# One place of x for both pairs of batch tiles, and gathers that do not pause between the pairs

## The chip, the cores and the metric

The kernel runs on one core of one Trainium2 chip. The metric is the device time of one execution in microseconds, the median of several; lower is better.

## What is computed

A recommendation model's forward pass for 512 samples. 26 sparse fields each pick one row of 64 numbers from a table of 6250 rows; all pairs of a sample's 26 rows are multiplied to a gram matrix, whose upper triangle (325 numbers) is taken; the 13 dense inputs, the 26 x 64 embedded numbers and the 325 inner products go through one layer of 2002 units with relu, and one output with a sigmoid.

```
sparse_embed = emb_tables[field_idx[None, :], x_sparse]      # 512 x 26 x 64
z = sparse_embed.reshape(B, N_FIELDS * K)
gram = jnp.einsum('bik,bjk->bij', sparse_embed, sparse_embed)
inner = gram[:, iu, ju]                                       # upper triangle
dnn_in = jnp.concatenate([x_dense, z, inner], axis=-1)        # 512 x 2002
h = jax.nn.relu(dnn_in @ w1 + b1)
out = jax.nn.sigmoid(h @ w2 + b2)
```

## The kernel before

**Tiles.** The batch is four tiles of 128 samples, worked as two pairs, (0, 1) and (2, 3). The inputs of the layer are 16 tiles of up to 128 rows: 13 tiles of embedded numbers ("z") and 3 tiles of inner products and dense inputs ("inner"). The z tiles come in groups, six groups of four fields (two tiles each) and one of two fields (one tile). The 2002 columns are worked in two halves of two chunks each. One "product" is one tile of x of one batch tile times one half of the weights: six matmuls, since x and w are each split into a rounded part and a rest (hi times hi, hi times lo, lo times hi), for two chunks (L1057 to L1063).

**The path of x.** POOL gathers the rows of a group by indirect DMA, one DMA for each 32 samples of four fields (L818 to L822), into a ring E of five places; a small memset and a wait on it stand between any two gathers. DVE transposes a group into T (or T6) (L927 to L942), the two-field group passes through two small copies on ACT and two on DVE into X24 (L844, L943). ACT casts to x_hi (L852 to L869), DVE subtracts to x_lo (L951 to L955), and PE uses both.

**Gram.** The same transposed fields are copied on ACT and DVE into ET, operands of the gram matmuls (L870, L956). There are eight gram rounds on PE of 64 small matmuls each (L1016 to L1038), four for the first pair and four for the second. After each round ACT and DVE copy the results to G; when a tile is complete, SP sends G into x_in, partly by way of DRAM (L780 to L802), and the inner tiles go through x_hi and x_lo as the z tiles did.

**Weights.** SP loads pieces (one tile, one half, 500 KB) into a ring w_raw of five places; ACT casts a piece to w_hi, DVE subtracts its two chunks to w_lo, both in rings of seven pieces. A w_raw place is free when w_lo of the piece five before it is done (L772), a w_hi place when PE is through with the piece seven before it (L842). Each piece serves two products, one for each tile of a pair; the second pair loads all weights again. The results gather in PSUM, and DVE drains them against w2 (L974 to L1001).

**What T, X24 and ET share in the kernel before.** T, T6, X24 and ET have room for one pair. Tile 2 takes the places of tile 0, and tile 3 those of tile 1. So a transpose of the second pair waits on DVE for the first pair's operand copies of that part (L932 to L935), the small copies likewise (L847, L946), and an operand copy of the second pair waits until the first pair's four gram rounds are over (L872, L958). x_hi and x_lo have columns for all 512 samples.

**The pause.** The gathers follow ARRIVALS: fourteen groups of the first pair, then the second pair's, group by group for tiles 2 and 3. Ahead of arrival 16, the first four-field group of the second pair, POOL waits until four gram rounds are done:

```
PAUSE, RESUME = 16, 4
...
if k >= ER:
    pool.wait_ge(turned, k - ER + 1)
if k == PAUSE:
    pool.wait_ge(gram_done, RESUME)
```

**The order of the work.** Each engine's instructions are in a fixed order, written when the program is built by make_orders (L214). It plays the work through with fixed durations: each operation is offered to an engine when what it needs is done, and each engine takes, of the operations that are ready, the one wanted first by PE. PE follows a list by hand (make_todo, L130), of which the planner may take a later step (up to six ahead) when the first one is not ready. The gathers' landing, with the pause, is part of this play (L265 to L281), so the orders of ACT, DVE, PE and SP depend on it. On the chip each engine keeps to its order, and waits for semaphores where the data is not there.

Of the kernel before, what the change touches and what calls it, by code (L numbers as in the profile page):

```python
# [13 lines left out]
P = 128  # L14
# [4 lines left out]
Q = 32  # L19
# [53 lines left out]
PAUSE, RESUME = 16, 4  # L73
# [140 lines left out]
def make_orders():  # L214
# [91 lines left out]
    def update():  # L306
# [28 lines left out]
        for k, (bt, g) in enumerate(ARRIVALS[:len(e_landed)]):  # L335
            if ("turn", k) in done or (k and ("turn", k - 1) not in done):
                continue
            free = all_done(et_ops(bt - 2, [part_of(g)])) if bt >= 2 else 0.0
            if free is not None:
                offer_once("dve", ("turn", k), max(e_landed[k], free + HOP))  # L340
        for bt in range(BT):
            for part, (a, b) in enumerate(ET_PARTS):
                at = all_done([("x_lo", bt, g) for g in range(a, b)])
                free = all_done([("gram", n) for b in SPLIT for n in gram_rounds(b)]) if bt >= 2 else 0.0
                if at is not None and free is not None:
                    for op in et_ops(bt, [part]):
                        for engine in ("act", "dve"):
                            offer_once(engine, op, max(at, free + HOP))
            if bt < 2 or ("moved", bt - 2) in done:
                moved = done.get(("moved", bt - 2), 0.0)  # L350
                for n in gram_rounds(bt):
                    if ("gram", n) in done:
                        for op in evac_ops(n, bt):
                            for engine in ("act", "dve"):
                                offer_once(engine, op, max(done["gram", n], moved) + HOP)
            at = all_done([op for n in gram_rounds(bt) for op in evac_ops(n, bt)])
            if at is not None and ("moved", bt) not in done:
                at = max(at, done.get(("moved", bt - 1), 0.0) - 5.0)
# [3 lines left out]
                for m, later in enumerate((3.4, 8.4, 8.6)):  # L362
                    offer_once("act", ("x_hi", bt, IN_KEY + m), at + later)
# [92 lines left out]
    def run(engine, op):  # L456
        begin = max(clock[engine], ready[engine].pop(op))
        other = "dve" if engine == "act" else "act"
        end = begin + length(engine, op)
        clock[engine] = end + 0.03  # L460
        orders[engine].append(op)
        kind = op[0]
        if kind in ("et", "evac"):
            ready[other].pop(op)
            done[op] = end
        elif kind == "x24":
            done[op + (engine,)] = end
            if op + (other,) in done:
                offer("act", ("x_hi", op[1], LAST), max(end, done[op + (other,)]) + HOP)
        elif kind == "park":  # L470
            done[op + (engine,)] = end
        elif kind == "turn":
            done[op] = end
            bt, g = ARRIVALS[op[1]]
            if g == LAST:
                offer("act", ("x24", bt), end + HOP)
                offer("dve", ("x24", bt), end + HOP)
            else:
                offer("act", ("x_hi", bt, g), end + HOP)
# [88 lines left out]

def drained_count(cell):
    return max(k for k, op in enumerate(DRAINS) if op[1] == cell) + 1  # L570
# [37 lines left out]
def build(nc, dense_t, idx, base, emb, w1, w2, b2, out, gram_dram):  # L608
    with ExitStack() as ctx:
# [85 lines left out]

        def x_group(bt, g):

            b = slice(bt * P, (bt + 1) * P)
            if g == LAST:
                return X24[:, bt % 2, :], x_hi[:, ZT - 1, b], x_lo[:, ZT - 1, b]  # L700
            return T[:, bt % 2, g], x_hi[:, 2 * g:2 * g + 2, b], x_lo[:, 2 * g:2 * g + 2, b]

        def x_inner(bt, m):

            b, rows = slice(bt * P, (bt + 1) * P), KROWS[ZT + m]
            return x_in[0:rows, bt, m, :], x_hi[0:rows, ZT + m, b], x_lo[0:rows, ZT + m, b]
# [5 lines left out]
        def x24_copy(bt, a, h):  # L712

            to = X24[64 * h:64 * h + 64, bt % 2, :].rearrange("k (j a s) -> k j a s", j=2, a=2)
            return to[:, :, a, :], T6[64 * a:64 * a + 64, bt % 2, :, h, :]

        def et_copy(bt, part, i, h, half):
# [4 lines left out]
            if half is None:  # L722
                to, s = ET[64 * r + Q * h:64 * r + Q * h + Q], slice(0, Q)
            else:
                to = ET[64 * half + Q * h:64 * half + Q * h + Q, GROUPS // 4 * r:GROUPS // 4 * (r + 1)]
                s = slice(Q // 2 * half, Q // 2 * (half + 1))
            if a == LAST:
                src = X24[64 * h + Q * i:64 * h + Q * i + Q, r, :].rearrange("k (j s) -> k j s", j=4)[:, :, s]
                return to[:, :, :, 4 * WIDE + i, :].rearrange("k s j v -> k j s v"), src.rearrange("k j (s v) -> k j s v", v=2)
            if b == a + 1:  # L730
                src = T[Q * i:Q * i + Q, r, a, h, :].rearrange("k (j s) -> k j s", j=4)[:, :, s]
                return to[:, :, :, 4 * a + i, :].rearrange("k s j v -> k j s v"), src.rearrange("k j (s v) -> k j s v", v=2)
            src = T[Q * i:Q * i + Q, r, a:b, h, :].rearrange("k g (j s) -> k g j s", j=4)[:, :, :, s]
# [3 lines left out]
        def gram_operand(bt, group):  # L737

            if bt in SPLIT:
                half, n = divmod(group, GROUPS // 2)  # L740
                return ET[64 * half:64 * half + 64, GROUPS // 4 * bt + n // 2, :, :, n % 2]
            return ET[64 * (bt % 2):64 * (bt % 2) + 64, group // 2, :, :, group % 2]

# [87 lines left out]
        def _(act):  # L831
# [5 lines left out]
            for op in ACT_OPS:  # L837
# [14 lines left out]
                if op[0] == "x_hi":  # L852
                    bt, g = op[1:]
                    if g >= IN_KEY:
# [47 lines left out]
        def _(dve):  # L902
# [15 lines left out]
            for op in DVE_OPS:  # L918
# [8 lines left out]
                if op[0] == "turn":  # L927
# [4 lines left out]
                    if bt >= 2 and g == LAST:  # L932
                        dve.wait_ge(x24_by_act, bt - 1)
                    elif bt >= 2:
                        dve.wait_ge(et_by_act, et_count("act", bt - 2, [part_of(g)]))  # L935
                    if g == LAST:
                        src = E[:, k % ER, 0:2, :].rearrange("p j (h c) -> p j h c", h=2)
                        nc.vector.transpose(T6[:, bt % 2], src).then_inc(turned, 1)
                    else:
                        src = E[:, k % ER].rearrange("p j (h c) -> p j h c", h=2)  # L940
                        to = T[:, bt % 2, g].rearrange("p h (j s) -> p j h s", j=4)
# [62 lines left out]
        def _(pe):  # L1004
# [6 lines left out]
            for step in PE_OPS:  # L1011
# [27 lines left out]
                if step[0] == "product":  # L1039
# [17 lines left out]
                    xh = x_hi[0:KROWS[t], t, bt * P:(bt + 1) * P]  # L1057
                    xl = x_lo[0:KROWS[t], t, bt * P:(bt + 1) * P]
# [79 lines left out]
```

## Time and profile before

| | |
|---|---|
| median of 3 runs | 215.84 us (215.67 to 219.81) |
| profiled execution, device time | 216.13 us |
| its span | 213.8 us |
| TensorE clock granted, mean over the span | 0.997 |
| PE busy | 200.1 us |
| DVE busy | 147.3 us |
| ACT busy | 130.1 us |
| POOL busy | 128.1 us |
| read from HBM | 37.71 MB |

The profile is of one execution. Engines: PE is TensorE's matmuls, PEld its weight loads, which overlap PE, DVE is VectorE, ACT ScalarE, POOL GpSimd, SP SyncE, which issues most DMAs. Times are in us from the start of the span unless marked ns. "L942" is line 942 of the kernel. Of an instruction the profile can say how long its engine stood idle before it, and what ended that. A POOL interval of a gather is its issue; the rows land later.

### The profile page before, as it was taken

Reading aid. Unit: us, or ns where it says so; the run is one execution under the profiler, and the core shown is the slowest. Engines: PE = TensorE matmul, PEld = TensorE weight load, DVE = VectorE, ACT = ScalarE, POOL = GpSimd, SP = SyncE. Lnnn points to the kernel's source line nnn. Section 1 sums busy time; section 2 is a strip of 40 time slices with the busy share of each in tenths; the row PEclk is TensorE's granted clock in tenths of the full one; section 3 lists DMA queues with packets and bytes.
Section 4 is the critical chain, followed back from the end, with each engine's and each line's share of the span. In section 5 each row is a group of like instructions: output and inputs, shape, how many; then the busy total and the mean of one; then the engine's idle time right before and its main releaser. Section 6 shows DMA issues by size and latency. Waiting matters only on the chain.

```text
span 213.8 us, 3900 instructions
## 1 busy us (share of the span) xinstructions
PE 200.1 (94%) x1340; PEld 160.7 (75%) x1340; DVE 147.3 (69%) x345; ACT 130.1 (61%) x258; POOL 128.1 (60%) x210
## 2 busy tenths in 40 slices
PE   8779998999898999999998999997999999999993
PEld 8646876887686788877886787785878888787882
DVE  3569348688818768779378986785788588673473
ACT  2656344698828849886448545985887577442201
POOL 5788887888788877128787887888888200000000
PEclk9999999999999999999999999999999999999998
DMA  5675999976575813335978676787985737023100
GB/s 159 211 201 194 291 341 342 320 245 233 163 267 123 293 38 78 77 66 150 312 265 223 170 213 179 209 255 248 303 260 175 221 106 214 23 39 59 32 0 0
DMA packets 15388, 39.00 MB, mean 182 GB/s; under 512 B 3881, under 2 KB 5281, under 8 KB 15369
## 3 DMA queue, kind: packets, MB, share of 16 engines
q1 hardware_dynamic: 11688, 35.27, 51.0%
q0 software_dynamic: 3328, 3.41, 8.1%
q8 instruction: 10, 0.16, 0.3%
q10 hardware_dynamic: 353, 0.08, 0.2%
q14 instruction: 9, 0.07, 0.1%
HBM read 37.71 MB, written 0.69 MB: 180 GB/s over the span
## 4 chain that ended last, share of the span: by engine, by line
PE 49%; POOL 28%; DMA 9%; issue 7%; DVE 4%; ACT 2%; POOLq 0%; DVEq 0%; ACTq 0%
PE slot L1062 44%; POOL E L819 25%; DMA E<-emb,row_idx 8%; PE slot L1035 4%; POOL pace L827 4%; DVE G L973 1%; ACT w_hi L843 1%; DMA x_idx<-idx 1%; DVE x_lo L955 1%; DVE slot L999 1%; DVE T L942 1%; ACT x_hi L869 0%; DVE w_lo L925 0%; ACT result L898 0%; DVE wrap L905 0%
## 5 line engine op out<-in xcount | busy, mean ns | idle before, releaser
L819 POOL DMA_INDIRECT E<-emb,row_idx x104 | 110.4, 1062 | 38.3 <-POOL pace L827 26.3
L1062 PE MATMUL slot<-w_hi,x_hi 128*128 128x500 f32 (+6 forms) x256 | 102.5, 401 | 8.9 <-DVE x_lo L955 7.5
L1062 PE MATMUL slot<-w_lo,x_hi 128*128 128x500 f32 (+6 forms) x256 | 99.9, 390 | 0.0
L1062 PE MATMUL slot<-w_hi,x_lo 128*128 128x500 f32 (+6 forms) x256 | 99.6, 389 | 0.0
L925 DVE TENSOR_TENSOR w_lo<-w_raw,w_hi 128x500 fp32r<-128x500 f32 (+6 forms) x128 | 80.2, 671 | 16.2 <-ACT w_hi L843 15.6
L843 ACT CAST w_hi<-w_raw 128x1000 fp32r<-128x1000 f32 (+6 forms) x64 | 65.4, 1029 | 25.5 <-DMA w_raw<-w 13.4
L1062 PEld LDWEIGHTS slot<-w_hi,x_hi 128*128 128x128 f32 (+3 forms) x256 | 48.2, 188 | 24.1 <-DVE x_lo L955 12.5
L1062 PEld LDWEIGHTS slot<-w_hi,x_lo 128*128 128x128 f32 (+3 forms) x256 | 48.3, 189 | 9.8
L1062 PEld LDWEIGHTS slot<-w_lo,x_hi 128*128 128x128 f32 (+3 forms) x256 | 48.5, 189 | 9.1 <-issue 0.2
L874 ACT COPY ET<-T 32x128 f32<-32x128 f32 (+4 forms) x90 | 32.5, 362 | 2.1
L942 DVE STREAM_TRANSPOSE T<-E 128x256 f32<-128x256 f32 x24 | 10.6, 443 | 19.5 <-DMA E<-emb,row_idx 19.4
L869 ACT CAST x_hi<-T 128x256 fp32r<-128x256 f32 x24 | 9.7, 405 | 19.9 <-DVE T L942 19.7
L827 POOL MEMSET pace<- 128x64 f32 x100 | 16.6, 166 | 0.1
L973 DVE COPY G<-slot 26x208 f32<-26x208 f32 x31 | 11.5, 370 | 5.4 <-PE slot L1035 4.4
L960 DVE COPY ET<-T 32x128 f32<-32x128 f32 (+3 forms) x54 | 13.7, 253 | 1.7
L887 ACT COPY G<-slot 26x208 f32<-26x208 f32 x33 | 10.7, 324 | 5.6 <-PE slot L1035 4.8
L999 DVE SCALAR_TENSOR_TENSOR slot<-slot,w_all 128x500 f32<-128x500 f32 (+1 forms) x16 | 10.7, 692 | 2.3 <-PE slot L1062 2.1
L955 DVE TENSOR_TENSOR x_lo<-T,x_hi 128x256 fp32r<-128x256 f32 x24 | 10.1, 421 | 2.7 <-ACT x_hi L869 2.5
L1035 PEld LDWEIGHTS slot<-ET 64*64 64x64 f32 x512 | 8.5, 135 | 3.4 <-issue 2.1
L1035 PE MATMUL slot<-ET 64*64 64x52 f32 x512 | 9.5, 221 | 0.5 <-DVE G L973 0.5
L861 ACT CAST x_hi<-x_in 117x128 fp32r<-117x128 f32 (+2 forms) x12 | 3.5, 298 | 9.6 <-DMA x_in<-G 4.9
L955 DVE TENSOR_TENSOR x_lo<-x_in,x_hi 117x128 fp32r<-117x128 f32 (+2 forms) x12 | 3.4, 289 | 8.3 <-ACT x_hi L861 8.2
(33 smaller groups left out, 47.6 us busy)
## 6 DMA issues: line engine op xcount, KB each, us to landing
w_raw<-w SPq DMA_DIRECT2D x32, 501.0 KB, 4.8
w_raw<-w SPq DMA_DIRECT2D x32, 500.0 KB, 4.5
E<-emb,row_idx POOLq DMA_INDIRECT x104, 3.9
w_all<-w SPq DMA_DIRECT2D x1, 1001.0 KB, 6.7
gram_dram<-G SPq DMA_DIRECT2D x8, 84.5 KB
x_in<-gram_dram SPq DMA_DIRECT2D x8, 42.0 KB
x_in<-G SPq DMA_DIRECT2D x4, 58.5 KB
x_in<-G SPq DMA_DIRECT2D x4, 19.5 KB
```

What stands on the lines that cost most here:

```text
L819: nc.gpsimd.indirect_dma_start(out=E[:, k % ER, j, :], out_offset=None, in_=emb_rows, in_offset=bass.IndirectOffsetOnAxis(ap=row_idx[:, at ...
L827: nc.gpsimd.memset(pace[:], 0.0).then_inc(paced, 1)
L843: nc.scalar.copy(w_parts(m)[0], w_source(m)).then_inc(w_hi_ready, 1)
L874: nc.scalar.copy(*et_copy(bt, part, i, h, half)).then_inc(et_by_act, 1)
L925: nc.vector.tensor_tensor(lo[:, cols], w_source(m)[:, cols], hi[:, cols].bitcast(F32), ALU.subtract)\
L942: nc.vector.transpose(to, src).then_inc(turned, 1)
L955: nc.vector.tensor_tensor(lo, src, hi.bitcast(F32), ALU.subtract).then_inc(x_split, 1)
L960: nc.vector.tensor_copy(*et_copy(bt, part, i, h, half)).then_inc(et_by_dve, 1)
L973: nc.vector.tensor_copy(gram_place(bt % 2, s, rnd), gram_view(bt, s, b)).then_inc(g_copied_dve, 1)
L999: nc.vector.scalar_tensor_tensor(out=acc, in0=acc, scalar=0.0, in1=w2_all[:, at:at + width], op0=ALU.max, op1=ALU.mult, accum_out=parts[:, ...
L1035: last = nc.tensor.matmul(slot[AUX[bt]][64 * c:64 * c + 64, at:at + 2 * FIELDS], e.rearrange("k s f -> k (s f)"), e[:, :, 0:FIELDS], start ...
L1062: last = nc.tensor.matmul(slot[s][:, q * BANK:q * BANK + CHUNKS[h][q][1]], x, w[:, cols], start=(first and m == 0), stop=(end and m == 2))
```

## The change

Both pairs use the same columns of x_hi and x_lo: tile 2 takes those of tile 0, tile 3 those of tile 1 (two times 256 instead of 512 columns each, 32 KB less on each partition). In return T, T6 and X24 get places for all four tiles, and ET for both pairs (30 KB more). The waits for the old sharing go: those of the second pair's transposes, small copies and operand copies. A wait for the new sharing comes: ACT's x_hi of the second pair waits until the first pair's products that read this group's columns are done. POOL's wait at arrival 16 goes. POOL clears the pad rows of ET with one memset for each pair. The planner knows all of it: it plays the gathers without the pause, and offers an x_hi when its columns are free.

```diff
@@ -70,7 +70,6 @@
-PAUSE, RESUME = 16, 4
@@ -271,10 +270,6 @@
-            if k == PAUSE:
-                if ("gram", RESUME - 1) not in done:
-                    return
-                pool_at = max(pool_at, done["gram", RESUME - 1] + HOP)
@@ -289,6 +284,12 @@
+    def x_free(bt, tiles):
+
+        if bt < 2:
+            return 0.0
+        return all_done([("p", "product", PIECE["A", t, h], b) for t in tiles for h in (0, 1) for b in (0, 1)])
@@ -335,17 +336,22 @@
-            free = all_done(et_ops(bt - 2, [part_of(g)])) if bt >= 2 else 0.0
-            if free is not None:
-                offer_once("dve", ("turn", k), max(e_landed[k], free + HOP))
+            offer_once("dve", ("turn", k), e_landed[k])
+        for bt, g in [(bt, g) for bt in range(BT) for g in range(GROUPS_Z)]:
+            if g == LAST:
+                turned = all_done([("x24", bt, e) for e in ("act", "dve")])
+            else:
+                turned = done.get(("turn", ARRIVALS.index((bt, g))))
+            free = x_free(bt, GROUP_TILES[g])
+            if turned is not None and free is not None:
+                offer_once("act", ("x_hi", bt, g), max(turned, free) + HOP)
...
-                free = all_done([("gram", n) for b in SPLIT for n in gram_rounds(b)]) if bt >= 2 else 0.0
-                if at is not None and free is not None:
+                if at is not None:
                     for op in et_ops(bt, [part]):
                         for engine in ("act", "dve"):
-                            offer_once(engine, op, max(at, free + HOP))
+                            offer_once(engine, op, at)
@@ -566,6 +570,12 @@
+def replaced_count(g):
+
+    tiles = GROUP_TILES[g] if g < GROUPS_Z else [ZT + g - IN_KEY]
+    return max(released_count(PIECE["A", t, h]) for t in tiles for h in (0, 1))
@@ -621,14 +631,14 @@
-        T = sb("T", [P, 2, WIDE, 2, P], F32)
-        T6 = sb("T6", [P, 2, 2, 2, Q], F32)
-        X24 = sb("X24", [P, 2, P], F32)
-        ET = sb("ET", [P, GROUPS // 2, 4, Q, 2], F32)
+        T = sb("T", [P, BT, WIDE, 2, P], F32)
+        T6 = sb("T6", [P, BT, 2, 2, Q], F32)
+        X24 = sb("X24", [P, BT, P], F32)
+        ET = sb("ET", [P, 2, GROUPS // 2, 4, Q, 2], F32)
...
-        x_hi = sb("x_hi", [P, NT, BATCH], F32R)
-        x_lo = sb("x_lo", [P, NT, BATCH], F32R)
+        x_hi = sb("x_hi", [P, NT, 2 * P], F32R)
+        x_lo = sb("x_lo", [P, NT, 2 * P], F32R)
@@ -693,16 +703,19 @@
+        def x_cols(bt):
+            return slice(bt % 2 * P, (bt % 2 + 1) * P)
@@ -807,14 +820,13 @@
-            nc.gpsimd.memset(ET[:, :, :, FIELDS:Q, :], 0.0).then_inc(et_pad_ready, 1)
+            for pair in (0, 1):
+                nc.gpsimd.memset(ET[:, pair, :, :, FIELDS:Q, :], 0.0).then_inc(et_pad_ready, 1)
...
-                if k == PAUSE:
-                    pool.wait_ge(gram_done, RESUME)
@@ -844,13 +856,13 @@
-                    if bt >= 2:
-                        act.wait_ge(et_by_dve, et_count("dve", bt - 2, [part_of(LAST)]))
...
                     bt, g = op[1:]
+                    if bt >= 2:
+                        act.wait_ge(piece_done, replaced_count(g))
@@ -869,8 +881,6 @@
-                    if bt >= 2:
-                        act.wait_ge(gram_done, last_round(SPLIT[-1]) + 1)
@@ -929,22 +939,16 @@
-                    if bt >= 2 and g == LAST:
-                        dve.wait_ge(x24_by_act, bt - 1)
-                    elif bt >= 2:
-                        dve.wait_ge(et_by_act, et_count("act", bt - 2, [part_of(g)]))
...
-                    if bt >= 2:
-                        dve.wait_ge(et_by_act, et_count("act", bt - 2, [part_of(LAST)]))
...
-                    if bt >= 2:
-                        dve.wait_ge(gram_done, last_round(SPLIT[-1]) + 1)
@@ -1017,7 +1019,7 @@
-                        pe.wait_ge(et_pad_ready, 1)
+                        pe.wait_ge(et_pad_ready, 2)
```

The rest of the diff replaces the indices of these tiles (bt % 2 by bt in T, T6 and X24, the pair's index in ET, x_cols in x_hi and x_lo), and moves the planner's offer of x_hi for the inner tiles into the same form, with its wait for free columns.

## Rows read from the trace of the kernel before

**Rows 1.** The page, part 1: busy us, share of the span, instructions.

```profile
PE 200.1 (94%) x1340; PEld 160.7 (75%) x1340; DVE 147.3 (69%) x345; ACT 130.1 (61%) x258; POOL 128.1 (60%) x210
```

**Rows 2.** The chain that ended last, in order of time: start us, us, what.

```profile
92.96 1.21 PE slot L1035 x64
...
94.96 0.95 POOL E L819
...
159.53 15.28 PE slot L1062 x66
...
186.97 22.86 PE slot L1062 x99
```

**Rows 3.** The timeline of POOL around the pause; in brackets the idle time before.

```profile
85.09 0.95 POOL L819 DMA_INDIRECT E<-emb,row_idx  x1 [0.27 <-POOL pace L827]
...
94.96 0.95 POOL L819 DMA_INDIRECT E<-emb,row_idx  x1 [8.75 <-PE slot L1035]
...
96.35 0.95 POOL L819 DMA_INDIRECT E<-emb,row_idx  x1 [0.27 <-POOL pace L827]
```

**Rows 4.** The timeline of PE: its four stops from 112 to 160 us.

```profile
116.28 0.39 PE L1062 MATMUL slot<-w_hi,x_lo 128*128 128x500 f32 x1
117.98 0.49 PE L1062 MATMUL slot<-w_hi,x_hi 128*128 128x500 f32 x1 [1.30 <-DVE x_lo L955]
118.31 0.39 PE L1062 MATMUL slot<-w_lo,x_hi 128*128 128x500 f32 x1
...
132.90 0.39 PE L1062 MATMUL slot<-w_hi,x_lo 128*128 128x500 f32 x1
134.00 0.50 PE L1062 MATMUL slot<-w_hi,x_hi 128*128 128x500 f32 x1 [0.71 <-DVE x_lo L955]
...
146.16 0.40 PE L1062 MATMUL slot<-w_hi,x_lo 128*128 128x500 f32 x1
148.07 0.50 PE L1062 MATMUL slot<-w_hi,x_hi 128*128 128x500 f32 x1 [1.52 <-DVE x_lo L955]
...
158.89 0.38 PE L1062 MATMUL slot<-w_hi,x_lo 128*128 128x500 f32 x1
159.53 0.49 PE L1062 MATMUL slot<-w_hi,x_hi 128*128 128x500 f32 x1 [0.25 <-DVE x_lo L955]
```

**Rows 5.** The waits from 112 to 160 us: total us, times, longest us.

```profile
DVE T L942 <- DMA E<-emb,row_idx: 8.1, 5, 2.9
...
PE slot L1062 <- DVE x_lo L955: 3.8, 4, 1.5
...
ACT w_hi L843 <- PE slot L1062: 1.2, 3, 0.6
```

**Rows 6.** Busy us by stretch: PE, PEld, DVE, ACT, POOL, clock, DMA share, GB/s.

```profile
86.00:95.00 9.00, 8.75 (x156) 7.03 (x155) 6.62 (x21) 7.44 (x19) 0.25 (x3) 1.00 0.26 49
```

**Rows 7.** All gathers (line L819): duration ns min/median/max, and issue to landing.

```profile
L819 POOL DMA_INDIRECT E<-emb,row_idx x104: 944/952/1529, 3.4 to 165.9; - x104
...
DMA to landing us min/median/max: 2.4/3.9/6.4
```

**Rows 8.** The timeline of POOL at the start.

```profile
0.88 0.74 POOL L810 MEMSET ET<- 128x768 f32 x1
3.37 1.09 POOL L819 DMA_INDIRECT E<-emb,row_idx  x1 [1.75 <-DVE row_idx L912]
```

**Rows 9.** The timeline of DVE among the first pair's inner tiles.

```profile
98.57 1.26 DVE L925 TENSOR_TENSOR w_lo<-w_raw,w_hi 117x500 fp32r<-117x500 f32 x2
...
104.13 0.45 DVE L942 STREAM_TRANSPOSE T<-E 128x256 f32<-128x256 f32 x1 [1.56 <-DMA E<-emb,row_idx]
```

**Rows 10.** The timeline of PE among the first pair's inner tiles.

```profile
97.31 0.49 PE L1062 MATMUL slot<-w_hi,x_hi 123*128 123x502 f32 x1 [0.23 <-DVE x_lo L955]
...
100.17 0.39 PE L1062 MATMUL slot<-w_hi,x_hi 117*128 117x500 f32 x1
```

**Rows 11.** The timeline of ACT ahead of the stop at 117.98 us.

```profile
116.38 1.03 ACT L843 CAST w_hi<-w_raw 128x1000 fp32r<-128x1000 f32 x1 [0.50 <-DMA w_raw<-w]
```

More of the change, by code:

```diff
@@ L361, in update @@
                 sp_events.append((at + 4.0, ("fetch", bt)))
-                for m, later in enumerate((3.4, 8.4, 8.6)):
-                    offer_once("act", ("x_hi", bt, IN_KEY + m), at + later)
+            for m, later in enumerate((3.4, 8.4, 8.6)):
+                free = x_free(bt, [ZT + m])
+                if ("moved", bt) in done and free is not None:
+                    offer_once("act", ("x_hi", bt, IN_KEY + m), max(done["moved", bt] - 8.8 + later, free + HOP))
         for c, steps in cells.items():
@@ L467, in run @@
             done[op + (engine,)] = end
-            if op + (other,) in done:
-                offer("act", ("x_hi", op[1], LAST), max(end, done[op + (other,)]) + HOP)
         elif kind == "park":
@@ L477, in run @@
                 offer("dve", ("x24", bt), end + HOP)
-            else:
-                offer("act", ("x_hi", bt, g), end + HOP)
         elif kind == "x_hi":
@@ L694, in w_parts @@
             return (w_hi[0:KROWS[t], m % HL, 0:HALF_W[h]], w_lo[0:KROWS[t], m % HL, 0:HALF_W[h]])
+        def x_cols(bt):
+            return slice(bt % 2 * P, (bt % 2 + 1) * P)
         def x_group(bt, g):
-            b = slice(bt * P, (bt + 1) * P)
+            b = x_cols(bt)
             if g == LAST:
-                return X24[:, bt % 2, :], x_hi[:, ZT - 1, b], x_lo[:, ZT - 1, b]
-            return T[:, bt % 2, g], x_hi[:, 2 * g:2 * g + 2, b], x_lo[:, 2 * g:2 * g + 2, b]
+                return X24[:, bt, :], x_hi[:, ZT - 1, b], x_lo[:, ZT - 1, b]
+            return T[:, bt, g], x_hi[:, 2 * g:2 * g + 2, b], x_lo[:, 2 * g:2 * g + 2, b]
         def x_inner(bt, m):
-            b, rows = slice(bt * P, (bt + 1) * P), KROWS[ZT + m]
+            b, rows = x_cols(bt), KROWS[ZT + m]
             return x_in[0:rows, bt, m, :], x_hi[0:rows, ZT + m, b], x_lo[0:rows, ZT + m, b]
@@ L712, in x24_copy @@
         def x24_copy(bt, a, h):
-            to = X24[64 * h:64 * h + 64, bt % 2, :].rearrange("k (j a s) -> k j a s", j=2, a=2)
-            return to[:, :, a, :], T6[64 * a:64 * a + 64, bt % 2, :, h, :]
+            to = X24[64 * h:64 * h + 64, bt, :].rearrange("k (j a s) -> k j a s", j=2, a=2)
+            return to[:, :, a, :], T6[64 * a:64 * a + 64, bt, :, h, :]
         def et_copy(bt, part, i, h, half):
@@ L722, in et_copy @@
             if half is None:
-                to, s = ET[64 * r + Q * h:64 * r + Q * h + Q], slice(0, Q)
+                to, s = ET[64 * r + Q * h:64 * r + Q * h + Q, 1], slice(0, Q)
             else:
-                to = ET[64 * half + Q * h:64 * half + Q * h + Q, GROUPS // 4 * r:GROUPS // 4 * (r + 1)]
+                to = ET[64 * half + Q * h:64 * half + Q * h + Q, 0, GROUPS // 4 * r:GROUPS // 4 * (r + 1)]
                 s = slice(Q // 2 * half, Q // 2 * (half + 1))
             if a == LAST:
-                src = X24[64 * h + Q * i:64 * h + Q * i + Q, r, :].rearrange("k (j s) -> k j s", j=4)[:, :, s]
+                src = X24[64 * h + Q * i:64 * h + Q * i + Q, bt, :].rearrange("k (j s) -> k j s", j=4)[:, :, s]
                 return to[:, :, :, 4 * WIDE + i, :].rearrange("k s j v -> k j s v"), src.rearrange("k j (s v) -> k j s v", v=2)
             if b == a + 1:
-                src = T[Q * i:Q * i + Q, r, a, h, :].rearrange("k (j s) -> k j s", j=4)[:, :, s]
+                src = T[Q * i:Q * i + Q, bt, a, h, :].rearrange("k (j s) -> k j s", j=4)[:, :, s]
                 return to[:, :, :, 4 * a + i, :].rearrange("k s j v -> k j s v"), src.rearrange("k j (s v) -> k j s v", v=2)
-            src = T[Q * i:Q * i + Q, r, a:b, h, :].rearrange("k g (j s) -> k g j s", j=4)[:, :, :, s]
+            src = T[Q * i:Q * i + Q, bt, a:b, h, :].rearrange("k g (j s) -> k g j s", j=4)[:, :, :, s]
             at = to[:, :, :, 4 * a:4 * b, :].rearrange("k s j (g i) v -> k g j s i v", i=4)
@@ L740, in gram_operand @@
                 half, n = divmod(group, GROUPS // 2)
-                return ET[64 * half:64 * half + 64, GROUPS // 4 * bt + n // 2, :, :, n % 2]
-            return ET[64 * (bt % 2):64 * (bt % 2) + 64, group // 2, :, :, group % 2]
+                return ET[64 * half:64 * half + 64, 0, GROUPS // 4 * bt + n // 2, :, :, n % 2]
+            return ET[64 * (bt % 2):64 * (bt % 2) + 64, 1, group // 2, :, :, group % 2]
         def gram_view(bt, s, bank):
@@ L931, in _ @@
                     dve.wait_ge(e_landed[k % ER], landed[k % ER])
-                    if bt >= 2 and g == LAST:
-                        dve.wait_ge(x24_by_act, bt - 1)
-                    elif bt >= 2:
-                        dve.wait_ge(et_by_act, et_count("act", bt - 2, [part_of(g)]))
                     if g == LAST:
                         src = E[:, k % ER, 0:2, :].rearrange("p j (h c) -> p j h c", h=2)
-                        nc.vector.transpose(T6[:, bt % 2], src).then_inc(turned, 1)
+                        nc.vector.transpose(T6[:, bt], src).then_inc(turned, 1)
                     else:
                         src = E[:, k % ER].rearrange("p j (h c) -> p j h c", h=2)
-                        to = T[:, bt % 2, g].rearrange("p h (j s) -> p j h s", j=4)
+                        to = T[:, bt, g].rearrange("p h (j s) -> p j h s", j=4)
                         nc.vector.transpose(to, src).then_inc(turned, 1)
@@ L1056, in _ @@
                     hi, lo = w_parts(RANK[n])
-                    xh = x_hi[0:KROWS[t], t, bt * P:(bt + 1) * P]
-                    xl = x_lo[0:KROWS[t], t, bt * P:(bt + 1) * P]
+                    xh = x_hi[0:KROWS[t], t, x_cols(bt)]
+                    xl = x_lo[0:KROWS[t], t, x_cols(bt)]
                     for q, cols in enumerate(CHUNK_COLS[h]):
```

## The prediction

> **What bounds the kernel now.** I read the page's busy shares first: PE is busy 94% of the span and no other engine over 69%, its own weight load apart [rows 1]. So time can only come out of the few microseconds in which PE does not run, and the question is which of them the change touches. Then the chain that ended last, in order of time: it leaves PE after the fourth gram round at 94.17 us, runs along POOL's gathers from 94.96, and comes back to PE for good only at 159.53 [rows 2]. Between these two moments the end is set by when the second pair's gathers land, though PE looks nearly full. POOL's timeline shows how that stretch begins: the gather at 94.96 sat idle for 8.75 us behind a PE gram round, where its neighbours have 0.27 us before them [rows 3]. That is the pause.
>
> What the late gathers cost PE is read from its own timeline. Inside a run one matmul starts 0.23 us after the last (66 in 15.28 us [rows 2]). Four times it starts later, each time for x_lo [rows 4]: 117.98 - 116.28 = 1.70, 134.00 - 132.90 = 1.10, 148.07 - 146.16 = 1.91, 159.53 - 158.89 = 0.64. Less 0.23 each that is 1.47 + 0.87 + 1.68 + 0.41 = 4.43 us. After such a stop the second matmul follows after 0.33 instead of 0.23 (118.31 [rows 4]): four times 0.10 more, 4.83 us in all. The waits of this stretch agree: PE waited for x_lo four times and for nothing else, and DVE's transposes stood 8.1 us for gathered rows [rows 5]. Near the end PE is not held up: the last 99 matmuls, from 186.97, run through in 22.86 us [rows 2].
>
> **The change part by part.**
>
> *The pause goes.* The next gather can issue 8.75 - 0.27 = 8.48 us earlier, at 86.48. One gather costs 96.35 - 94.96 = 1.39 us of POOL [rows 3]. Number, order and ring stay, so all 48 remaining gathers shift by about 8.48 us. The stretch into which the first of them move is quiet: POOL is busy 0.25 of 9 us there, and the DMA engines are at 0.26 [rows 6]. At the last stop PE would come 4.83 us earlier and its data 8.48, so 3.65 us of lead remain where there was none; at the three stops before, more. All four stops go: -4.83 us. The bounds: no gain at all if the data is late for another reason, no more than 4.83, as no other stop hangs on these gathers.
>
> Here a rule bears. The trace has gathers between 0.94 and 1.53 us of POOL, median 0.95 [rows 7]. The Trainium skill (SBUF — State Buffer, "Who interferes with whom") says that a VectorE copy in a two-port mode holds, for its whole length, a port pair that it shares with GpSimd, and that GpSimd, which writes these gathers' descriptors, fully blocks meanwhile. The gathers moved forward would run beside DVE's operand copies of the second tile; by the rule each of the six that fit into the old pause could be stretched, and by the spread of the rows that is 6 x 0.58 = 3.5 us. The lead at the last stop would shrink from 3.65 to 0.2 us. The rows lean against the full price, since their median is at their minimum.
>
> *The second pair gets its own T, T6, X24 and ET; waits go.* Its transposes no longer wait for the first pair's operand copies, nor its operand copies for the fourth round. In the trace the transposes waited for DMA alone [rows 5], so this by itself removes nothing: 0.
>
> *x_hi and x_lo at half width.* The same casts and subtracts of the same shapes go to other columns: 0. But ACT's x_hi of the second pair now waits until the first pair's products of those tiles are over. Queued behind it on ACT are the w_hi casts, behind them w_lo on DVE and, through w_lo, the weight loads on SP. Both pairs use the groups in the same order. The first pair's last z product stands right behind the fourth gram round, at some 94 us; that group's second-pair rows arrive last of all, and the stop at 159.53 is still for an earlier group [rows 2]. The inner tiles' x of the second pair comes after gram rounds that start after 159.53 + 15.28 = 174.8. The wait costs 0. Were that cover gone, w_hi would stop behind it, and PE would live on the ring of seven pieces; that the ring is full shows in ACT's waits for PE, three in this stretch, 1.2 us in all [rows 5].
>
> *A second memset of pad rows on POOL*, the twin of the first (0.74 us): it ends at 0.88 + 2 x 0.74 = 2.36, and the first gather starts at 3.37 after 1.75 idle microseconds for DVE's indices [rows 8]. Cost 0; without that cover 0.74.
>
> *What is moved.* The planner that writes the order for DVE, ACT, PE and SP sees the gathers earlier and puts the second pair's first transposes among the inner tiles' work, between some 94 and 104 us. DVE has little room there: the subtract for one inner piece ends at 98.57 + 1.26 = 99.83 [rows 9], and PE starts on it at 100.17 [rows 10], a lead of 0.34. A transpose (0.45 [rows 9]) ahead of it costs 0.45 - 0.34 = 0.11; two of them 0.56. If the transpose is reached before its rows have landed, DVE stands still with all behind it. The fourth gather of that group issues at 86.48 + 3 x 1.39 = 90.65 and lands 2.4 to 6.4 us later (median 3.9 [rows 7]): 93.1 to 97.1. DVE's copies of the fourth gram round can start at 94.17, so the worst wait is 2.9 us and the worst cost 2.9 + 0.45 - 0.34 = 3.0. At the other end it costs 0, or gains: a new order could remove PE's own inner stop at 97.31, 0.23 idle and 0.26 more, as each stop above costs beyond its idle time, about 0.5 [rows 10]. I take 0.2, near the 0.11, because at the median landing, 94.6, the rows are there before DVE has done the gram copies.
>
> *Weights.* With the stops gone PE wants pieces up to 4.83 us earlier. ACT is held by a full ring in this stretch and PE waited for no weight [rows 5]: 0. Late by as much as the whole shift, they would give back 4.83.
>
> *The end.* The second pair's gram rounds, their copies, the SP transfers behind them and the inner products hang on PE's own order and shift with it: 0.
>
> **Sum.** 216.13 (the profiled execution, span 213.8) - 4.83 + 0.2 = 211.5. The median of the runs, 215.84, is 0.29 lower: 211.2 there.
>
> **The rivals.**
>
> A, the forecast: 211.2. With no cost for the moved transposes it is 211.0, with the inner stop gone too 210.5, and with 0.9 for them 211.9; runs differ by some 0.3. Chance 0.64.
>
> B, a stop stays. The first, because there it is order and not arrival: before 117.98 the x_hi of the fourth tile stands on ACT behind a w_hi cast of 1.03 us that had itself waited 0.50 for its weights [rows 11]. Against it: the transposes' waits on DVE before it go, and the planner orders anew. Then 211.2 + 1.57 = 212.8. Chance 0.15. Or the last, 0.51 us, if gathers are stretched until the lead is gone: 211.7. The Trainium skill's rule above would do that. Chance 0.05.
>
> C, slower: an in-order wait on DVE. PE's wait for gathers in the z phase is replaced by DVE's wait for them in the inner phase. One group stopped at its worst costs 3.0 and gives 214.0 (0.06). If the next group, 4 x 1.39 later, is stopped as badly, 6.0 is lost against 4.83 gained: 215.84 + 1.2 = 217.0 (0.05). It turns slower from about 5 us of standstill in sum. For it: the transpose at 104.13 did wait 1.56 us [rows 9]. Against it: the DMA engines are quiet where the first group would land [rows 6].
>
> D, the change does not do what it says: the gathers leave early, but the ring of five places holds them again, as a place is free only when its transpose has run. Then POOL pauses later instead and the time stays at 215.8. Against it: the first group's place is wanted by the sixth, at 86.48 + 20 x 1.39 = 114.3, ten microseconds after even the old place of that transpose, 104.13 [rows 9]. Chance 0.05.
>
> **How the numbers follow.** About 2% (4.3 us) is what a measurement of this kernel can tell from no change; faster by that means under 211.5. A reaches it in some seven of ten: 0.64 x 0.72 = 0.46. Slower by 2% means over 220.2, beyond C's 217.0: 0.03. The rest, 0.51, lies within. The range goes from 210.2, A's lower end with the runs' spread, to 215.6: it takes in A, B and C's first case and leaves out C's second, D and a little below.
>
> **What would show it.** Right: the idle of 8.75 us on POOL and the four stops of rows 4 are gone, and the second pair's transposes find their rows there, or wait while PE runs. B: a stop of about 1.6 us near 116 us with the small copies or x_hi just ahead of it. C: a transpose standing on DVE for DMA between 94 and 104 us, and stops of PE in the inner tiles. D: POOL idle for a transpose. The prediction is wrong if PE stops elsewhere for as long as it stopped here.

## The result, and the profile after

The changed kernel takes 214.46 us (median; 212.87 to 217.42) and the kernel before, timed in turn with it, 216.08 us. The ratio is 0.9939 (95% interval 0.9913 to 0.9965): 0.6% faster, where 2.1% was forecast. Of the 4.6 us between 215.84 and 211.2, the medians show 1.6 in this comparison and 2.5 in a second one (run 1 below). A ratio leaves out a kernel's slower executions (over 1.5% above its fastest), which the medians contain; run 3's profiled execution is one of them, and the means below go without it.

The profiled execution took 215.05 us, its span 212.9. On the page, part 1, PE is busy longer than before in a span that is 0.9 us shorter [rows 1].

```profile
PE 201.9 (95%) x1340; PEld 163.3 (77%) x1340; DVE 147.2 (69%) x344; ACT 130.0 (61%) x259; POOL 129.1 (61%) x211
```

The timeline of POOL, from 88 to 91 us, then at its start:

```profile
88.07 0.95 POOL L831 DMA_INDIRECT E<-emb,row_idx  x1 [0.27 <-POOL pace L839]
89.45 0.95 POOL L831 DMA_INDIRECT E<-emb,row_idx  x1 [0.27 <-POOL pace L839]
90.84 0.95 POOL L831 DMA_INDIRECT E<-emb,row_idx  x1 [0.27 <-DVE T L944]
...
0.87 1.42 POOL L824 MEMSET ET<- 128x768 f32 x2
3.23 1.09 POOL L831 DMA_INDIRECT E<-emb,row_idx  x1 [0.94 <-DVE row_idx L922]
```

The pause of 8.75 us is gone [rows 3]. The two memsets still end before the indices are there: 0.94 us idle are left [rows 8].

The timeline of PE, where its first stop was [rows 4], and the waits from 112 to 160 us, where there were four [rows 5]:

```profile
118.40 0.39 PE L1064 MATMUL slot<-w_hi,x_lo 128*128 128x500 f32 x1
120.09 0.49 PE L1064 MATMUL slot<-w_hi,x_hi 128*128 128x500 f32 x1 [1.30 <-DVE x_lo L959]
```

```profile
ACT w_hi L855 <- DMA w_raw<-w: 7.2, 8, 1.8
...
ACT w_hi L855 <- PE slot L1064: 3.4, 6, 1.0
DVE T L948 <- DMA E<-emb,row_idx: 2.3, 2, 1.2
...
PE slot L1064 <- DVE x_lo L959: 1.3, 1, 1.3
```

One wait of PE for x_lo is left of four, and it is the first: 120.09 - 118.40 - 0.23 = 1.46 us, as long as before (1.47). DVE waits 2.3 us for gathered rows instead of 8.1. The other three stops are gone.

A new loss stands earlier. The gram rounds of 91 to 97 us, in the timelines of PE, DVE and ACT after the change:

```profile
91.56 1.19 PE L1037 MATMUL slot<-ET 64*64 64x52 f32 x64
94.84 1.18 PE L1037 MATMUL slot<-ET 64*64 64x52 f32 x64 [0.53 <-DVE G L975]
99.43 0.51 PE L1064 MATMUL slot<-w_hi,x_hi 123*128 123x502 f32 x1 [0.47 <-DVE x_lo L959]
...
93.12 1.58 DVE L975 COPY G<-slot 26x208 f32<-26x208 f32 x4 [1.39 <-PE slot L1037]
96.31 0.76 DVE L975 COPY G<-slot 26x208 f32<-26x208 f32 x2 [0.70 <-PE slot L1037]
...
93.12 1.37 ACT L897 COPY G<-slot 26x208 f32<-26x208 f32 x4 [1.17 <-PE slot L1037]
96.31 1.38 ACT L897 COPY G<-slot 26x208 f32<-26x208 f32 x4 [0.57 <-PE slot L1037]
```

and of PE and DVE before it:

```profile
89.98 1.18 PE L1035 MATMUL slot<-ET 64*64 64x52 f32 x64
92.96 1.18 PE L1035 MATMUL slot<-ET 64*64 64x52 f32 x64 [0.25 <-DVE G L973]
...
91.23 1.58 DVE L973 COPY G<-slot 26x208 f32<-26x208 f32 x4 [1.09 <-PE slot L1035]
94.20 0.36 DVE L973 COPY G<-slot 26x208 f32<-26x208 f32 x1 [0.47 <-PE slot L1035]
```

The copies to G start 93.12 - 91.56 = 1.56 and 96.31 - 94.84 = 1.47 us after the first matmul of their round; before it was 91.23 - 89.98 = 1.25 and 1.24. So the fourth round, which waits for the third's copies, starts 0.28 us later (idle 0.53 instead of 0.25), and the inner tiles, whose rows come from the fourth round's copies, 0.24 later (idle 0.47 instead of 0.23 [rows 10]). ACT's copies start at the same two moments as DVE's. So it is not DVE that is late: the word that the round is done reaches both engines late.

To compare kernels I split each profiled execution at two points of PE's timeline: the start of the product behind the fourth gram round ("head" up to there) and the start of the last product ("tail" between them).

| profiled executions | head, us | tail, us |
|---|---|---|
| with the pause: before; runs 5, 8 | 94.07; 93.60, 93.69 (mean 93.79) | 114.89; 114.63, 114.94 (mean 114.82) |
| with the pause: run 3, in no mean | 94.85 | 116.64 |
| without: after; runs 1, 2 | 95.95; 94.78, 94.07 (mean 94.93) | 111.85; 112.37, 112.53 (mean 112.25) |
| without, and x_hi moved: runs 4, 6 | 95.44, 94.49 | 110.10, 110.41 |

In the first pair of traces the head costs 95.95 - 94.07 = 1.88 and the tail gains 3.04. Between the means the head costs 1.1 and the tail gains 2.6.

### The profile page after: what moved, and what is told of

Its sections match the earlier page's. It is cut to its first block, busy times and chain, and to the rows that moved or that the text cites. A ratio compares the mean times of both kernels' runs of the same rounds, so it can differ in the third digit from the quotient of the medians.

```text
span 212.9 us, 3901 instructions
## 1 busy us (share of the span) xinstructions
PE 201.9 (95%) x1340; PEld 163.3 (77%) x1340; DVE 147.2 (69%) x344; ACT 130.0 (61%) x259; POOL 129.1 (61%) x211
## 4 chain that ended last, share of the span: by engine, by line
PE 68%; POOL 9%; DVE 8%; DMA 8%; issue 4%; ACT 2%; DVEq 0%; ACTq 0%; POOLq 0%
PE slot L1064 63%; POOL E L831 8%; PE slot L1037 5%; DMA w_raw<-w 4%; DMA E<-emb,row_idx 3%; DVE w_lo L935 3%; DVE G L975 2%; DVE slot L1001 1%; DVE x_lo L959 1%; ACT w_hi L855 1%; POOL pace L839 1%; DMA x_idx<-idx 1%; ACT x_hi L881 1%; DVE T L948 0%; DVE X L953 0%
## 5 line engine op out<-in xcount | busy, mean ns | idle before, releaser
L831 POOL DMA_INDIRECT E<-emb,row_idx x104 | 110.8, 1066 | 29.0 <-POOL pace L839 26.3
L962 DVE COPY ET<-T 32x128 f32<-32x128 f32 (+4 forms) x54 | 14.2, 263 | 1.7
L1009 PE MATMUL slot<-ones 128*128 128x128 f32 x50 | 8.6, 354 | 1.0 <-POOL ones L822 1.0
```

Of the source, the lines that this page charges most:

```text
L831: nc.gpsimd.indirect_dma_start(out=E[:, k % ER, j, :], out_offset=None, in_=emb_rows, in_offset=bass.IndirectOffsetOnAxis(ap=row_idx[:, at ...
L962: nc.vector.tensor_copy(*et_copy(bt, part, i, h, half)).then_inc(et_by_dve, 1)
```

## The experiments

Times are medians; each ratio is against the kernel before in the same comparison.

**Run 1, the changed kernel again.** No edit.

> The changed kernel once more, unaltered, for a second trace and its spread. My theory now: the stop of PE ahead of the first product of tile 3 (120.09 us in the first trace, 1.5 us) is order on ACT and stands again; the three later stops of the kernel before do not. From the first product of the last z tile after the fourth gram round to the last product it should again take some 3 us less than before (before 114.9, first trace 111.9). Rival: what was lost ahead of 96 us in the first trace (1.9 us against before, with a stop of 2.1 us at 33 us and a lower granted clock behind it) is the change's own cost; then it is here again. By my theory it is chance and is here smaller or absent.

213.71 us against 216.26, ratio 0.9884 (0.9828 to 0.994). The first stop is there again, with 1.78 us; the three others are gone again. The head is 94.78, so most of the 1.88 us of the first trace does not return; the part at the gram rounds does (copies 1.48 and 1.59 us after the rounds' starts).

**Run 2, the pause alone taken out of the kernel before.** Memory stays shared; the arrival named does not exist.

```diff
-PAUSE, RESUME = 16, 4
+PAUSE, RESUME = 99, 4
```

> The kernel before with the pause alone taken out, in POOL's program and in the planner; one pair's places for T, T6, X24 and ET as before. All four orders are those of the changed kernel. If the pause is what the gain hangs on, and the own places add nothing, this is as fast as the changed kernel, 0.990 to 0.996 of before. Rival: the transposes now wait on DVE for the first pair's copies, in which case DVE stands between 95 and 105 us and the ratio is 0.997 or more.

213.17 us, 0.9871 (0.9818 to 0.9924): as much as the change as a whole. The orders of all engines come out the same as in the changed kernel, and the waits for the shared places do not bind. First stop 1.66 us, the later three gone; PE's waits from 112 to 160 us:

```profile
PE slot L1062 <- DVE x_lo L955: 1.5, 1, 1.5
```

**Run 3, the own places, with the pause.**

```diff
+PAUSE, RESUME = 16, 4
...
+            if k == PAUSE:
+                if ("gram", RESUME - 1) not in done:
+                    return
+                pool_at = max(pool_at, done["gram", RESUME - 1] + HOP)
...
+                if k == PAUSE:
+                    pool.wait_ge(gram_done, RESUME)
```

> The changed kernel with the pause put back, in POOL's program and in the planner; own places for the second pair, x of half width, second memset stay. All four orders are those of the kernel before. If memory and memset cost and give nothing, 0.998 to 1.002 of before, with all four stops back and the idle of 8.7 us on POOL. Rival: the new layout or the memset costs 1 to 1.5 us ahead of 96 us; then the ratio is 1.004 or more.

216.09 us, 0.9956 (0.9912 to 1.0). The waits from 112 to 165 us:

```profile
DVE T L955 <- DMA E<-emb,row_idx: 10.8, 6, 3.4
PE slot L1071 <- DVE x_lo L966: 5.5, 4, 2.0
```

All four stops are back. The places by themselves bring nothing that can be told from no change.

**Run 4, the order on ACT.** In the changed kernel, the fourth tile's last x_hi goes ahead of the operand copies and the weight cast in front of it.

```diff
+_a = ORDERS["act"]
+_a.remove(("x_hi", 3, LAST))
+_a.insert(_a.index(("et", 2, 0, 0, 0, None)), ("x_hi", 3, LAST))
```

> The changed kernel with one instruction moved in ACT's order: x_hi of tile 3's two-field group goes ahead of four operand copies and the w_hi cast that follow it now. Order theory: the stop of PE at 120 us (1.46 + 0.10) goes, since its small copies end at 116.6 and PE wants the product at 118.6; the ratio falls by about 0.007 against the changed kernel, to 0.984 to 0.989 of before. Rival: the drain of the slot or the weights behind it are what comes last; then the stop stays, or moves to one of the next products, and the time is that of the changed kernel.

212.49 us, 0.9815 (0.977 to 0.9859). The timeline of ACT in the changed kernel, around the stop:

```profile
115.63 1.03 ACT L855 CAST w_hi<-w_raw 128x1002 fp32r<-128x1002 f32 x1 [1.30 <-DMA w_raw<-w]
116.57 1.28 ACT L884 COPY ET<-X 32x128 f32<-32x128 f32 x4
118.44 1.03 ACT L855 CAST w_hi<-w_raw 128x1000 fp32r<-128x1000 f32 x1 [0.59 <-DMA w_raw<-w]
119.37 0.29 ACT L881 CAST x_hi<-X 128x128 fp32r<-128x128 f32 x1
```

and of run 4, ACT first, then PE:

```profile
114.89 1.03 ACT L858 CAST w_hi<-w_raw 128x1002 fp32r<-128x1002 f32 x1 [1.22 <-DMA w_raw<-w]
116.06 0.30 ACT L884 CAST x_hi<-X 128x128 fp32r<-128x128 f32 x1
116.27 1.30 ACT L887 COPY ET<-X 32x128 f32<-32x128 f32 x4
118.28 1.03 ACT L858 CAST w_hi<-w_raw 128x1000 fp32r<-128x1000 f32 x1 [0.72 <-DMA w_raw<-w]
...
117.74 0.39 PE L1067 MATMUL slot<-w_hi,x_lo 128*128 128x500 f32 x1
117.96 0.39 PE L1067 MATMUL slot<-w_hi,x_hi 128*128 128x500 f32 x1
```

In the changed kernel x_hi stood behind four operand copies and a cast that waited for its weights. Moved ahead of both, it runs 3.3 us earlier, and PE goes on after 0.22 us. What the copies and the cast cost apart was not run. The six executions of run 4 took 211.81 to 213.27 us, those of run 1, in the same comparison, 213.11 to 216.75.

**Run 5, other work on POOL in the pause.** Run 3 with six memsets of 0.68 us (a gather takes 0.95), each with its small one, in place of the idle time; a single run.

```diff
+                if k == PAUSE:
+                    for n in range(6):
+                        nc.gpsimd.memset(busy[:], 0.0).then_inc(busied, 1)
+                        ...
+                    pool.wait_ge(gram_done, RESUME)
```

> Own places, half-width x and the pause, as in the run with the pause put back, but POOL clears a scratch tile twelve times in the pause (six large and six small memsets, each with a wait) and then waits for the fourth gram round as before. In the traces with the pause the copies behind the third and fourth gram round start 1.23 to 1.25 us after the round's first matmul; without it 1.31 to 1.94. If POOL's own work or its semaphores cause that delay, it is here at least 1.4 again, and PE's stop ahead of the fourth round over 0.4. If the gathers' transfers cause it, both are as with the pause (1.25 and 0.25).

214.72 us. The timeline where the third round starts:

```profile
89.51 1.18 PE L1051 MATMUL slot<-ET 64*64 64x52 f32 x64
89.60 0.68 POOL L839 MEMSET busy<- 128x700 f32 x1
90.76 0.37 DVE L989 COPY G<-slot 26x208 f32<-26x208 f32 x1 [1.00 <-PE slot L1051]
```

The copy starts after 1.25 us, as with an idle POOL. So it is not POOL's being busy, with memsets at least, that delays the copies. The memsets ended before the fourth round, so that round tells nothing.

**Run 6, the pause out of the kernel before, and x_hi moved.** Run 2's edit and run 4's; the memory stays as before.

> The kernel before, in its memory, with two edits: the pause out, and x_hi of tile 3's two-field group ahead of the operand copies on ACT. By the theory that the pause and this order are all, and own places give nothing, 0.978 to 0.986 of before, no stop of PE between 100 and 170 us. Rival: without own places DVE's waits for the first pair's copies cost something; then 0.988 or more, with DVE standing for ACT copies near 100 us.

211.57 us against 216.29, 0.9803 (0.9763 to 0.9843): the shortest of all, with two edits and none of the change's memory, and without a stop of PE between 100 and 170 us. Its interval overlaps run 4's.

**Run 7, gathers back behind the third round.** Run 4 with this wait, the orders unchanged:

```diff
+                if k == 16:
+                    pool.wait_ge(gram_done, 3)
```

> The run with x_hi moved ahead, with a shorter pause in POOL's program alone: arrival 16 waits for three gram rounds, not four; the orders stay. Gathers leave at some 91.5 us, 5 us later than without a pause and 3.5 earlier than with the old one. If gathers beside the third round delay its copies, these start 1.25 us after the round's first matmul and PE's stop ahead of the fourth round is 0.25 again. The lead theory: PE then needs the last groups 4.5 us earlier than in the kernel before and gets them 3.5 earlier, so that stops of 0.5 to 2 us in sum come back in the z phase, and the ratio is 0.984 to 0.992 of before, behind the version without a pause. Rival: the lead was never needed in full; then no stop, and the ratio is that of the run without pause (0.9815) or lower.

215.89 us, 0.9988 (0.9956 to 1.0021). The timeline of DVE and of PE, and the busy time by stretch (length; PE, PEld, DVE, ACT, POOL busy; clock, DMA share, GB/s):

```profile
110.39 0.45 DVE L953 STREAM_TRANSPOSE T<-E 128x256 f32<-128x256 f32 x1 [5.91 <-DMA E<-emb,row_idx]
110.76 0.45 DVE L964 TENSOR_TENSOR x_lo<-x_in,x_hi 123x128 fp32r<-123x128 f32 x2
```

```profile
108.52 0.38 PE L1069 MATMUL slot<-w_hi,x_lo 111*128 111x500 f32 x1
111.06 0.49 PE L1069 MATMUL slot<-w_hi,x_hi 123*128 123x502 f32 x1 [2.16 <-DVE x_lo L964]
```

```profile
110.90:115.00 4.10, 3.94 (x11) 3.17 (x12) 3.99 (x13) 1.73 (x3) 3.28 (x7) 0.59 0.18 50
```

A transpose stood 5.91 us on DVE, an inner tile's subtract behind it, and PE stopped for 2.16. This is rival C's mechanism. After the stop the granted clock of 4.1 us was 0.59, mostly the lower of its two levels, 1.2 GHz. Here the third round's copies, without a gather beside them, started after 1.25 us, the fourth's, with gathers, after 1.71. The orders are run 4's, and the tail is 114.57 us instead of 110.10: with late gathers the new order keeps none of the gain. Early gathers under the old order were not run.

**Run 8, the kernel before, against itself.** No edit.

> The kernel before, unaltered, for a second trace and as a measure of spread: ratio 0.995 to 1.005. The four stops of 112 to 160 us are there again; their sum says how far the gain of the change hangs on how fast gathers happen to land: 4.0 to 7 us, with the run with the pause put back at 6.1 and the first trace at 4.4.

217.49 us, 1.0102 (1.004 to 1.0164). Two equal kernels came out 1% apart, and the interval leaves out 1. So differences of about 1% between single comparisons, such as 213.17 against 213.71, carry nothing here. The 0.6% of the result is no larger; it rests on 32 executions of each kernel, on runs 1 and 2, which go the same way, and on the stops that the traces show. The four stops stand here again, with 1.25 + 1.55 + 0.68 + 0.89 = 4.37 us in all.

**Run 9, a later store.** Run 4, but SP sends the first tile's G only when the fourth round is done; a single run.

```diff
+                        sp.wait_ge(gram_done, 4)
```

> The run with x_hi moved ahead, without a pause, but SP's store of tile 0's gram waits until the fourth round is done, so that beside the third round only gathers run and no store or fetch. In the traces so far copies start 1.25 to 1.32 us after a round's first matmul where gathers run alone (first round), 1.23 to 1.25 where stores run alone, and 1.31 to 1.94 where both run. If it takes both, the copies behind the third round start at 1.25 to 1.32 here and PE's stop ahead of the fourth is 0.25 to 0.32. If the gathers alone do it, it is 1.4 or more. The time is worse by some 4 us, as the inner tiles come later; only the delay is read.

217.34 us, the inner rows being later by the edit itself. The third round's copies started after 1.46 us and the fourth round idled 0.44, with gathers and without that store. So the store is not needed for the delay in the third round.

**Run 10, a shorter pause that the planner knows.** Run 3 with RESUME at 3, and the move of x_hi behind the same piece's cast.

```diff
+PAUSE, RESUME = 16, 3
...
+_a.insert(_a.index(("hi", 37)) + 1, ("x_hi", 3, LAST))
```

> The run with a pause until the third round, but the planner knows of it, so that DVE's orders have the transposes later (x_hi of tile 3 ahead on ACT as there). If what made that run slow is DVE standing 5.9 us at a transpose ahead of the inner tile's x_lo, the stop of PE before the first pair's inner products near 108 to 111 us (2.2 us, with a lower granted clock behind it) goes; the transpose then waits while PE runs, and the ratio is 0.980 to 0.990 of before. Stops of up to 2 us in the z phase may come back. Rival: the lost time comes from the gathers' landing whatever the order; then the stop near 110 stays or moves by a product or two and the ratio is over 0.993.

215.96 us, 0.9951 (0.9902 to 1.0001). With its own order PE does not stop near 110 us. But the waits from 112 to 160 us show the old ones again:

```profile
DVE T L958 <- DMA E<-emb,row_idx: 7.4, 4, 2.6
...
PE slot L1074 <- DVE x_lo L969: 3.2, 3, 1.6
```

Three stops, 1.17 + 0.72 + 1.79 = 3.7 us. POOL stood 7.16 us instead of 8.75, and a start 1.6 us earlier is not enough.

## Why the prediction missed, step by step

*What bounds the kernel* held: the time came out of PE's stops, and which stops went followed the gathers.

*The pause goes: -4.83.* This term failed in one of its four stops, 1.57 of the 4.83 us. "All four stops go" took all four for late data. Three were: 0.87 + 1.68 + 0.41 + 0.30 = 3.26 us went and stayed away in every run without the pause. The first stayed (1.46, 1.78 and 1.66 us in after, run 1 and run 2). It is order: rival B's first form, priced at 212.8 with a chance of 0.15. The row had been read, w_hi waiting 0.50 for weights with x_hi behind it [rows 11]; it was weighed against the hope that the planner would order anew, and in the new order, too, x_hi stands behind a w_hi. Run 4 shows the cause by removing it: the stop goes, and with run 6 the tail falls by 2.0 us, from a mean of 112.25 to 110.26. The stop itself is 1.7 of that (a mean of 1.63, and 0.10 behind it); most of the rest is shorter stops among the inner tiles. The other three stops went with the earlier gathers: with late gathers the new order loses as much among the inner tiles (run 7), and an order planned for late gathers has three stops again (run 10).

*Weights: 0* failed with it. It looked at PE alone, which still waits for no weight. But w_raw's lateness (7.2 us of ACT's waits, 3.6 in the kernel before) holds whatever stands behind a w_hi on ACT, and there that was x_hi.

*"The stretch is quiet".* Missing from the sum: beside the gathers the copies after the third and fourth gram rounds start late, 0.28 + 0.24 = 0.5 us in the first trace, and 1.3 us in run 2. (The quiet stretch was quiet for POOL and the DMA engines; the prediction did not ask whether the gathers would delay the copies that wait there for PE.) With the pause the copies start after 1.23 to 1.25 us (before, runs 3, 5 and 8), without it after 1.31 to 1.94 (after, runs 1, 2, 4 and 6). The later the fourth round's copies, the later PE goes on among the inner tiles: 1.23 us goes with a stop of 0.40 beyond the usual 0.23, 1.31 with 0.49 (run 4), 1.47 with 0.63 (after), 1.59 with 0.81 (run 1), 1.63 with 0.82 (run 6), 1.71 with 0.87 (run 7) and 1.94 with 1.10 (run 2). In run 10 the copies started after 1.74 with no more than the usual stop, as there the fourth round's own matmuls ran 0.5 us longer. Memsets on POOL do not cause the delay (run 5), nor is the store needed (run 9). Gathers beside a round are not enough either: the first round of the kernel before runs beside them, and its copies start after 1.25 us. What in the gathers does it is open. The rest of the head's 1.88 us in the first trace stands before the gram rounds, where the two kernels' orders agree; run 1 (94.78) and run 2 (94.07, as before) do not have it. It is the low clock behind the stop at 33.51 us (last section): at that stop PE is 0.27 us later than in the kernel before (33.51 against 33.24), at the next stop of both 1.80 (57.85 against 56.05), with the stretch at 0.62 between them. Why that stop was longer, no run shows.

With both, the first trace adds up: in the tail -3.26 + 0.24 = -3.02 against the 3.04 read; in the head +1.88.

*Moved transposes: +0.2.* At the moved place they cost nothing: the one at 101.86 us found its rows, and PE stood for none. Rival C did not occur, as the rows were there; run 7 shows that the mechanism is real and that 5.91 us of standstill on DVE cost a stop of 2.16 us and the clock.

```profile
101.86 0.43 DVE L948 STREAM_TRANSPOSE T<-E 128x256 f32<-128x256 f32 x1
```

*Own places: 0, half-width x and ACT's added wait: 0, second memset: 0.* Right. Run 2 has the gain without them, run 3 has them without a gain, and the memset's cover is 0.94 us. *Rival D* fell: POOL does not pause later, of 29.0 us idle before its gathers 26.3 are waits for the small memsets.

*The last stop and the stretched gathers* (rival B's second form). The last stop went. The timeline of POOL and DVE after the change, and all gathers of 84 to 97 us (duration ns min/median/max):

```profile
89.45 0.95 POOL L831 DMA_INDIRECT E<-emb,row_idx  x1 [0.27 <-POOL pace L839]
89.49 0.20 DVE L962 COPY ET<-T 32x64 f32<-32x64 f32 x1
90.02 0.41 DVE L962 COPY ET<-T 32x64 f32<-32x64 f32 x1
```

```profile
L831 POOL DMA_INDIRECT E<-emb,row_idx x10: 949/950/1232, 83.9 to 96.7; - x10
```

The gather beside the operand copies took 0.95 us, as others do. It was a copy that was held: one that starts 0.04 us into the gather takes 0.20 us, one that starts 0.57 us into it takes 0.41 and ends 0.03 us after it. In the traces of the two kernels ten copies of this size run into the end of a gather, and all ten end 0.02 to 0.03 us after it, whenever they began. The Trainium skill (SBUF — State Buffer, "Who interferes with whom") says that of GpSimd and a copy in a two-port mode the one that issues first gets the port pair, and the other fully blocks. The prediction priced it with the copy first. The trace agrees that one of the two is held, but it is the copy, and only near the gather's end; whether these copies run in a two-port mode no run shows.

Gathers did get longer, but beside other work: DVE's subtracts of two operands, x_lo and w_lo.

```profile
101.23 1.53 POOL L831 DMA_INDIRECT E<-emb,row_idx  x1 [0.27 <-POOL pace L839]
100.68 1.26 DVE L935 TENSOR_TENSOR w_lo<-w_raw,w_hi 117x500 fp32r<-117x500 f32 x2
```

In the twelve traces, the first gather of each left out, 436 of the 888 gathers beside such a subtract took over 1.0 us, and 4 of the 348 without one, the longest 1.07. So the spread of up to 1.53 us that the prediction took as the price of copies belongs to subtracts. No run varied this, so it is seen together and not tested.

The forecast's place in the order of cases: A (0.64) was wrong by one stop and the new loss, B's mechanism was right, and its 212.8 lacked the 0.5 to 1.3 us at the gram rounds. That 214.46 lies within the stated 210.2 to 215.6 is luck in part: the range reached that far for C's first case (214.0), which did not occur.

## What to carry to other kernels

A stop that names a late producer has two possible causes, late data or a place in an in-order queue; ask of each stop separately what stood ahead of the producer on its own engine, and what that waited for. When only the queue holds it, earlier data brings nothing there; moving one instruction took 2.0 us off the tail, where taking out the pause took 2.6. Try the smallest part of a change alone: here one constant had all of the gain, and the memory rearrangement around it none that these runs can tell.

## What the runs showed of the hardware

- Copies that wait for a matmul round started up to 0.7 us later where gathers ran beside the third and fourth round (1.31 to 1.94 instead of 1.23 to 1.25 us after the round's first matmul), on ACT and DVE alike; beside the first round of the kernel before, gathers did not do it (1.25), nor did memsets of 0.68 us on POOL (1.25).
- Gathers and DVE's work lengthened beside each other: copies of 64 elements took up to 0.41 us instead of 0.19 to 0.20 when they ran into a gather's end (before and after), and gathers took up to 1.53 us instead of 0.95 beside subtracts of two operands (after; no run varied either).
- After PE stops of 1.91 us (33.51, after) and 2.16 us (111.06, run 7) the granted clock of the next 4.5 and 4.1 us was 0.62 and 0.59, mostly the 1.2 GHz level; after run 1's stop of 1.62 us at 119.43 and the kernel before's of 1.06 us at 33.24 it was 1.00. The stop's length alone does not settle it: in run 9 a stop of 2.73 us (97.79) was followed by 1.6 us at 1.00, and a second one, of 2.26 us, by 5.3 us at 0.53. The stretch in the changed kernel, with the stop that PE's timeline shows ahead of it, and then both in the kernel before:

```profile
33.51 0.49 PE L1064 MATMUL slot<-w_hi,x_hi 128*128 128x500 f32 x1 [1.91 <-DVE x_lo L959]
```

```profile
33.50:38.00 4.50, 4.49 (x13) 3.62 (x14) 4.21 (x8) 2.18 (x4) 3.69 (x7) 0.62 0.95 307
```

```profile
33.24 0.50 PE L1062 MATMUL slot<-w_hi,x_hi 128*128 128x500 f32 x1 [1.06 <-DVE x_lo L955]
```

```profile
33.00:38.00 5.00, 4.76 (x21) 3.99 (x22) 4.10 (x8) 2.08 (x4) 4.19 (x7) 1.00 0.96 343
```
